# GNN layer with residual blocks and layer norm: the atoms' loads and stores of the first part in two transfers each

### Which function is being tuned?

```python
xa = ssp(x)
g = rbf @ W_k2f
xi = ssp(xa @ W_i + b_i)
xj_feat = ssp(xa @ W_j + b_j)
pxj = g * xj_feat[idx_j]
xj = jax.ops.segment_sum(pxj, idx_i, num_segments=n_atoms)
m = xi + xj
for l in range(3):
    y = ssp(m)
    m = m + (ssp(y @ W_res1[l] + b_res1[l]) @ W_res2[l] + b_res2[l])
m = ssp(m)
out = _layernorm(x + u * x + (m @ W_out + b_out), axis=-1)
```

### Which lines change?

Every x load and every xi store of the first part is issued as two DMAs, the first with rows 0 to 3 of each partition, the second with rows 4 to 7. Both add to the same semaphore, so those who wait on it wait for 32 instead of 16. The bytes, the buffers and the order of the transfers stay; the second part is not touched.

```diff
             def first_x(g, q):
                 base = g * PAIR if g < PAIRS - 1 else LAST
-                sp.dma_start(x_ring[:, 2 * (g % 2) + q, :, :], x[base + q * GROUP:base + (q + 1) * GROUP, :]
-                             .rearrange("(p j) f -> p j f", j=TILES)).then_inc(s_xl[2 * (g % 2) + q], 16)
+                rows_of = x[base + q * GROUP:base + (q + 1) * GROUP, :].rearrange("(p j) f -> p j f", j=TILES)
+                for h in range(2):
+                    sp.dma_start(x_ring[:, 2 * (g % 2) + q, 4 * h:4 * h + 4, :],
+                                 rows_of[:, 4 * h:4 * h + 4, :]).then_inc(s_xl[2 * (g % 2) + q], 16)
...
-                sp.dma_start(rows_of[lo:lo + GROUP, :].rearrange("(p j) f -> p j f", j=TILES),
-                             z[:, 2 * (i % 2) + q, :, :]).then_inc(s_sp[2 * (i % 2) + q], 16)
+                tiles_of = rows_of[lo:lo + GROUP, :].rearrange("(p j) f -> p j f", j=TILES)
+                for h in range(2):
+                    sp.dma_start(tiles_of[:, 4 * h:4 * h + 4, :],
+                                 z[:, 2 * (i % 2) + q, 4 * h:4 * h + 4, :]).then_inc(s_sp[2 * (i % 2) + q], 16)
...
                 if c == 0:
                     pool.wait_ge(s_filled, 16 * CCHUNKS)
                     for k in range(4):
-                        pool.wait_ge(s_sp[k], 16 * DIRECT // 2)
+                        pool.wait_ge(s_sp[k], 32 * DIRECT // 2)
...
                         if i >= 2:
-                            dve.wait_ge(s_sp[slot], 16 * (i // 2))
+                            dve.wait_ge(s_sp[slot], 32 * (i // 2))
...
                 if b == 0:
-                    pe.wait_ge(s_xl[slot], 16 * (g // 2 + 1))
+                    pe.wait_ge(s_xl[slot], 32 * (g // 2 + 1))
```

More of the change, by code:

```diff
@@ L373, in _ @@
             for k in range(4):
-                sp.wait_ge(s_sp[k], 16 * ((PAIRS + 1 - k // 2) // 2))
+                sp.wait_ge(s_sp[k], 32 * ((PAIRS + 1 - k // 2) // 2))
             sp.wait_ge(s_xT, EGROUPS)
@@ L903, in _ @@
             for k in range(4):
-                dve.wait_ge(s_sp[k], 16 * ((PAIRS + 1 - k // 2) // 2))
+                dve.wait_ge(s_sp[k], 32 * ((PAIRS + 1 - k // 2) // 2))
             dve.wait_ge(s_bias, 2)
```

### What does the profiler show before the change?

One profiled execution on the slowest core, in us unless ns is written; L12 is line 12 of the kernel. 1 busy time (PEld: TensorE's weight loads), 2 busy tenths in 40 slices (PEclk: granted clock), 3 DMA queues, 4 the chain that ended last, 5 costly groups with the idle time before them and its releaser, 6 DMA issues.

```text
span 2272.7 us, 39275 instructions
## 1 busy us (share of the span) xinstructions
PE 2036.8 (90%) x9631; PEld 1273.0 (56%) x9793; DVE 1714.7 (75%) x4309; ACT 1975.4 (87%) x3726; POOL 1712.7 (75%) x1863
## 2 busy tenths in 40 slices
PE   2776999999960599999999999999999999999996
PEld 2676998999950244444444444444444444444443
DVE  2565998999950288888888888888888888888885
ACT  2565998999940599999999999999999999999995
POOL 7762777777756466667888888888888888888886
PEclk8888999999985799999999999999999999999998
DMA  8999998999953223233333334333333333333331
GB/s 283 409 407 355 260 270 231 261 261 261 263 130 27 48 102 111 102 111 148 128 122 138 138 138 148 148 148 129 124 134 139 138 148 148 148 134 123 131 138 65
DMA packets 140328, 388.91 MB, mean 171 GB/s; under 512 B 18619, under 2 KB 52135, under 8 KB 135127
## 3 DMA queue, kind: packets, MB, share of 16 engines
q1 hardware_dynamic: 97079, 319.28, 38.7%
q0 software_dynamic: 34496, 25.72, 7.9%
q10 hardware_dynamic: 8672, 42.93, 4.7%
HBM read 228.70 MB, written 159.15 MB: 171 GB/s over the span
## 4 chain that ended last, share of the span: by engine, by line
ACT 29%; PE 25%; issue 11%; DVE 2%; POOL 1%; ACTq 0%; DMA 0%; POOLq 0%; DVEq 0%; SPq 0%
ACT e L674 20%; PE ps L1174 12%; ACT t L685 9%; PE ps L1183 8%; PE ps L1150 4%; DVE uf L924 2%; PE ps L1162 1%; POOL message_sums L472 0%; ACTq L672 0%; POOL z L526 0%; DMA message_sums<-comb,rows 0%; POOL rstd L515 0%; DMA xj_nat<-message_sums 0%; DVE z L944 0%; DVE stats L953 0%
## 5 line engine op out<-in xcount | busy, mean ns | idle before, releaser
L1174 PE MATMUL ps<-ug,w 128*128 128x512 f32 x2352 | 1162.8, 610 | 8.4 <-issue 1.2
L924 DVE SCALAR_TENSOR_TENSOR ug<-t,ps 128x512 f32<-128x512 f32 x1176 | 762.9, 683 | 297.0 <-ACT t L685 286.0
L674 ACT ACTIVATE e<-ps 128x512 f32<-128x512 f32 x1372 | 790.9, 635 | 120.5 <-PE ps L1150 111.1
L1174 PEld LDWEIGHTS ps<-ug,w 128*128 128x128 f32 x2352 | 403.5, 189 | 527.4 <-DVE ug L924 374.3
L685 ACT ACTIVATE t<-e 128x512 f32<-128x512 f32 x784 | 515.6, 665 | 3.1
L685 ACT ACTIVATE t<-e,expb 128x512 f32<-128x512 f32 x588 | 452.9, 770 | 1.6
L472 POOL DMA_INDIRECT message_sums<-comb,rows x196 | 313.5, 1600 | 139.9 <-issue 132.0
L526 POOL TENSOR_SCALAR z<-z,rstd,shift 128x128 f32<-128x128 f32 x784 | 340.1, 458 | 20.8 <-POOL shift L521 20.8
L505 POOL TENSOR_TENSOR xj_nat<-xj_nat,xi_nat 128x1024 f32<-128x1024 f32 x78 | 184.7, 2368 | 157.8 <-DMA xi_nat<-atom_layer_results 157.8
L489 POOL TENSOR_TENSOR x_ring<-x_ring,u 128x1024 f32<-128x1024 f32 x98 | 230.7, 2380 | 96.5 <-DMA x_ring<-in_x_dram 96.4
L496 POOL TENSOR_TENSOR x_ring<-x_ring,brow 128x1024 f32<-128x1024 f32 x98 | 231.5, 2397 | 0.0
(11 more groups left out here) (118 smaller groups left out, 2477.7 us busy)
## 6 DMA issues: line engine op xcount, KB each, us to landing
x_ring<-in_x_dram SPq DMA_DIRECT2D x196, 512.0 KB, 5.4
xj_nat<-message_sums SPq DMA_DIRECT2D x98, 512.0 KB, 3.6
out_dram<-z SPq DMA_DIRECT2D x98, 512.0 KB, 2.6
message_sums<-start_rows ACTq DMA_DIRECT2D x40, 1024.0 KB, 12.4
atom_layer_results<-z SPq DMA_DIRECT2D x78, 512.0 KB, 3.8
xi_nat<-atom_layer_results SPq DMA_DIRECT2D x78, 512.0 KB, 4.5
srow<-source_rows SPq DMA_DIRECT2D x49, 256.0 KB
message_sums<-z SPq DMA_DIRECT2D x20, 512.0 KB, 21.3
```

Of the source, the lines that this page charges most:

```text
L674: nc.scalar.activation(e[:, q, h * HALF:(h + 1) * HALF], ps[:, bank(s, q) + h, :], ACT.Exp, **kw).then_inc(s_exp, 1)
L924: nc.vector.scalar_tensor_tensor(out=target[:, q, half], in0=t[:, q, half], scalar=CAP, in1=ps[:, lo + h, :], op0=ALU.min, op1=ALU.max).th ...
L1174: nc.tensor.matmul(ps[:, lo + h, :], w, ug[:, q, h * HALF:(h + 1) * HALF], start=bool(s % 2) and h == 0, stop=True, skip_group_check=True) ...
```

### How long did it take before?

| | before |
|---|---|
| median of 3 runs | 2274.73 us |
| profiled execution, own time | 2274.76 us |
| profiled execution, span | 2272.7 us |
| mean granted TensorE clock, share of full speed | 0.957 |
| busy: PE, DVE, ACT, POOL | 90%, 75%, 87%, 75% |
| DMA: packets, bytes | 140328, 388.91 MB |
| packets of the queue with the x loads and xi stores | 97079, 319.28 MB |

### Faster or slower?

New time over old: 1.0037, so close to no change.

The change made the kernel slightly slower: 2282.39 us against 2274.24 us (medians of 22 executions each), ratio 1.0037 with a 95% interval of 1.0019 to 1.0054, so about 8 us of 2274.

What follows compares the result with a forecast made beforehand. The prediction took GpSimd's chain of 49 scatter groups to bound the first part. Shorter packets gave -6 us and a later chain start +5, in sum -1 us, for a forecast of 2273 us, range 2254 to 2295.

Steps and rivals of the forecast that it cites:

- What bounds the first part: First part: ends at the start of GpSimd's scatter chain plus 49 periods; x loads and xi stores have tens of us slack.
- The term of the landings: Scatters under load: a small packet stands behind a shorter one, 0.15 us off each of some 42 groups, -6 us.
- The price of traffic: Scatter groups without gathers: 10.0 us while queues are loaded, 9.5 when empty, so about 0.5 us a group.
- way to the faster side: Loaded scatter groups: shorter packets take off the whole 0.5 us of traffic each, 20 us, for 2255 us; faster by over 0.5%: 0.30.
- The cost of a 2 KB packet: DMA queues: about 119 ns against 170 for 4 KB, estimated on a line between the means of q1 and q0.
- The start of the chain: DMA engines full from 130 to 200 us: twice as many packets for the atoms' bytes may cost 5 us.
- The way to the slower side: Overfilled DMA engines: landings 0.5 us later in 40 groups, start 5 us later, 2300 us; slower by over 0.5%: 0.28.

### Why was the prediction right or wrong?

The main cause of the measured outcome: **the xi stores in two transfers of 2 KB packets make the scatters of messages land later while the atoms' traffic runs, and these scatters are the one chain that sets the end of the first part.** The scatters are GpSimd's 49 groups of four indirect DMAs, each group issued after the landing of the one before; the gap is the time from the end of a group's last instruction to the start of the next group. The kernel took 2282.39 us against 2274.24, 8 us more. With the stores alone changed the kernel took 2285.36 us against 2272.84 (ratio 1.0058, interval 1.0036 to 1.008); with the loads alone changed it took 2273.55 against 2272.16, which can't be told from zero. In the traces the chain of 49 groups grew from 535.1 to 543.5 us, the mean gap under load from 3.97 to 4.21 us, and the start of the chain came no later.

- *What bounds the first part.* The prediction said that the end is the start of the scatters' chain plus 49 periods, with slack behind it for the atoms. That was right for the chain: it accounts for the whole 7.4 us of the span. It was too simple on the slack. With four transposes added to each of the last 37 steps of the atoms, which end some 90 us before the scatters do, the kernel got 8 us slower (2282.92 against 2274.57). While both run, the chain takes its pace from the atoms' step: over 16 groups in a row the groups started 11.03 us apart with a step of 11.03 us, and 11.55 apart when the step was made 11.47. The gap goes with the place in the step at which a group ends: in the traces of ten kernels its mean was 5.07 us for groups that ended 1 to 4 us after a step's load of edge attributes, 3.82 us for those that ended 8 us or more after it. That the atoms' loads and stores make the difference between these places is the likely reason; no run moved them by themselves.
- *The term of the landings: the step that failed.* The prediction took 0.15 us off each of 42 loaded groups, -6 us, because a small packet would stand behind a shorter one. Measured: 0.24 us more on the average of 37, +9 us. Shorter packets gave no gain at all: with packets of 2 KB in one transfer the kernel took 2273.11 us against 2272.16.
- *The price of traffic.* The prediction counted instructions in a stretch and got 10.0 us for a loaded group without gathers and 9.5 for one without load, so 0.5 us of traffic in each. The starts of the groups in the kernel before give 43.27 / 4 = 10.8 us and 77.40 / 8 = 9.7, so about 1.1 us. The most that its way to the faster side could give, 20 us, was too small by as much, though no part of it came. The first start in the 35th, 39th, 40th and 48th group:

```profile
609.19 1.55 POOL L472 DMA_INDIRECT message_sums<-comb,rows  x1 [2.76 <-issue]
...
652.46 1.55 POOL L472 DMA_INDIRECT message_sums<-comb,rows  x1 [2.55 <-issue]
...
665.05 1.55 POOL L472 DMA_INDIRECT message_sums<-comb,rows  x1 [5.44 <-issue]
...
742.45 1.55 POOL L472 DMA_INDIRECT message_sums<-comb,rows  x1 [2.49 <-issue]
```

- *The cost of a 2 KB packet.* The prediction estimated 119 ns on a line between two queues' means, 68 ns more for each former 4 KB. In the trace of the kernel before, 2 KB packets of the same queue had a median of 84 ns and 4 KB packets of 159: two cost 9 ns more than one, not 68. The line joined queues that do different work, scatters that add and plain loads.
- *The start of the chain.* The prediction expected +5 us from the full DMA engines up to 200 us. The chain started 1.1 us earlier in the profiled execution. The term was not there for this change. It was in the profiled executions of two others: with four transfers of 1 KB packets the chain started 9 us later than before, with two transfers over the halves of the partitions 17 us.
- *The way to the slower side.* The prediction named it rightly as later landings, 0.5 us in 40 groups and 5 us at the start, for 2300 us. Half of the first and nothing of the second came. But it gave as the reason that the packets would overfill the engines, and for this change that is refuted: 2 KB packets in one transfer brought the share from 225 to 640 us to 0.96 from 0.94, as the change did, at no cost. Where the share did rise to 1.01 the kernel lost more: 32 us with the halves of the partitions side by side, 13 us with four transfers of 1 KB packets.
- *The number.* 2273 us were predicted, practically no change, and 2282.39 came, inside the range of 2254 to 2295. A sum of two opposed guesses, -6 and +5, had no sign of its own to offer; measured, they were +9 and -1. That the time fell inside the range is owed to the width of the range, since the main term had the wrong sign.

Why only this combination hurts is not settled. Two transfers of 4 KB packets over alternate partitions cost nothing (2275.05 against 2272.84), 2 KB packets in one transfer nothing, the same halves for the loads nothing. With each half of a store written as one block without holes the ratio was 1.0028 (1.0011 to 1.0045), neither clear of zero cost by much nor clear of the full cost. An argument from the traces, not shown by a run made for it: the loss comes in whole steps of the atoms. A chain pushed out of the good place in the step, 8 us or more after its start, drifts through the bad ones and loses a step of 11.03 us. At the atoms' last store the kernel before was in its 39th group, the changed one in its 38th. Of 22 executions of the changed kernel 4 took 2268.8 to 2272.6 us, 14 took 2277.1 to 2287.6 and 4 took 2291.0 to 2296.4; of the kernel before 19 took 2267.4 to 2276.3 and 3 about 2282.5. If this is so, a small shift of a landing can decide over 11 us, and the size of the cost says little about the size of the push.

### What carries over to other kernels?

Where a serial chain of small DMAs sets the end, what counts is its round trip, and that has to be priced from the gaps between its groups, not from packet durations or the DMA busy share. Work with tens of us of slack can still set the pace of such a chain while both use the DMA engines, as it did here in a step of 11.03 us, so a change off the critical path is to be judged by how it shifts that rhythm. And the price of a packet size is read from packets of that size in the same queue, not from a line through another queue's.

### What did the runs show of the hardware?

- From 225 to 640 us, 4 KB packets of one queue took a mean of 187 ns when a transfer spanned 128 partitions, 186 ns over every second partition, and 219 ns over 64 adjacent ones; with those side by side, each transfer in two, the kernel took 2304.08 us against 2272.16.
- Below 1 the DMA busy share of the loaded stretch did not go with the time: 0.94 before, 0.96 with 2 KB packets in one transfer (no loss), 0.96 with the change (8 us lost), 0.91 with the slower atoms (8 us lost). The two kernels with a share of 1.01 lost 32 and 13 us.
- A GpSimd memset of 0.31 us between the wait for a landing and the next indirect DMA added 0.03 us to the gap (2.65 against 2.62, the last 8 groups): it fell into time that passes there anyway.
- Two streams of which neither was held by a wait for the other, the scatters and the atoms' loads and stores, ran in step: 16 groups started 11.03 us apart with a step of 11.03 us, 11.55 us apart with one of 11.47.
